# Feed-forward constants of the next layer in three small buffers, fetched ahead of the big weight pieces

## What was changed

The buffer `fvb` becomes three: `fvo` (2 columns, of which the output bias is read), `fvl` (3 columns, linear biases) and `fvg` (3 columns, gate biases), each with a semaphore of its own. In layers 1 to 5, `fvg` is issued in slot 10, behind the last GELU of the layer before; `fvl` in slot 15, behind its last product; `fvo` and `w2` in slot 16, behind its last update. The four attention pieces move to slot 17, and in every slot `reload` now comes ahead of `spread`. `running(layer)` picks the same layers as the tests that it replaces. The readers wait for the buffer that they read.

```diff
-        fva, fvb = sb("lt_fva", [P, 2]), sb("lt_fvb", [P, 7])
+        fva, fvo, fvl, fvg = [sb("lt_fv" + n, [P, k]) for n, k in (("a", 2), ("o", 2), ("l", 3), ("g", 3))]
...
+        def running(layer):
+
+            return not isinstance(layer, int) or 0 < layer < DEPTH
...
                 def reload(layer, s):
-                    later = not (isinstance(layer, int) and layer == 0)
-                    if s == 16:
+                    later = running(layer)
+                    if s == 17:
                         for j in range(GJ):
                             sp.wait_ge(wlow, layer * GJ + (j + 1))
                             load_group(sp, layer + 1, j)
...
+                    if later and s == 10:
+                        sp.wait_ge(fgd, layer * (3 * NP))
+                        load_columns(sp, fvg, "lt_fv", layer, 6, fvgld)
+                    if later and s == 15:
+                        sp.wait_ge(fhd, layer * (3 * NP))
+                        load_columns(sp, fvl, "lt_fv", layer, 3, fvlld)
                     if later and s == 16:
                         sp.wait_ge(fx, layer * (4 * NP))
-                        load_columns(sp, fvb, "lt_fv", layer, 2, fvbld)
+                        load_columns(sp, fvo, "lt_fv", layer, 2, fvold)
                         sp.wait_ge(fy, layer * NP)
                         load_columns(sp, w2, "lt_w2", layer, 0, w2ld)
 
                 def slot(L, s):
                     u1 = unit(L, s - 1)
+                    if not isinstance(L, int) or L < DEPTH:
+                        reload(L, s)
                     if u1:
                         spread(u1)
-                    if not isinstance(L, int) or L < DEPTH:
-                        reload(L, s)
...
                 def gelus(c):
                     if c[1] == 0:
-                        act.wait_ge(fvbld, c[0] * 16 + 16)
+                        act.wait_ge(fvgld, c[0] * 16 + 16)
...
                 def product(c, k):
                     o, n = DB[k]
+                    if c[1] == 0 and k == 0:
+                        dve.wait_ge(fvlld, c[0] * 16 + 16)
...
                 def update(c):
+                    if c[1] == 0:
+                        dve.wait_ge(fvold, c[0] * 16 + 16)
```

More of the change, by code:

```diff
@@ L558, in local_transformer_phase @@
         whigh, wlow, w1high, w1low = [sem("lt_" + n) for n in ("whigh", "wlow", "w1high", "w1low")]
-        w1ld, w2ld, fvald, fvbld, qsld, tabd, ipad, ist = [sem("lt_" + n) for n in (
-            "w1ld", "w2ld", "fvald", "fvbld", "qsld", "tabd", "ipad", "ist")]
+        w1ld, w2ld, fvald, fvold, fvlld, fvgld, qsld, tabd, ipad, ist = [sem("lt_" + n) for n in (
+            "w1ld", "w2ld", "fvald", "fvold", "fvlld", "fvgld", "qsld", "tabd", "ipad", "ist")]
         wrld, wold = [[sem(f"lt_{n}{j}") for j in range(GJ)] for n in ("wrld", "wold")]
@@ L602, in high_up @@
             act.wait_ge(w1ld, layer * 16 + 16)
-            if not isinstance(layer, int):
+            if running(layer):
                 act.wait_ge(fa, layer * (3 * NP))
@@ L626, in _ @@
                 load_columns(sp, fva, "lt_fv", 0, 0, fvald)
-                load_columns(sp, fvb, "lt_fv", 0, 2, fvbld)
+                load_columns(sp, fvo, "lt_fv", 0, 2, fvold)
+                load_columns(sp, fvl, "lt_fv", 0, 3, fvlld)
+                load_columns(sp, fvg, "lt_fv", 0, 6, fvgld)
                 sp.wait_ge(ist, 16)
@@ L1026, in gelus @@
                         into = PT_ if k == 1 else F_
-                        nc.scalar.activation(gl[0:n, k, :], into[0:n, :], ACT.Gelu, bias=fvb[0:n, 4 + k:5 + k]).then_inc(fgd, 1)
+                        nc.scalar.activation(gl[0:n, k, :], into[0:n, :], ACT.Gelu, bias=fvg[0:n, k:k + 1]).then_inc(fgd, 1)
                     nc.scalar.preload_act_table_set("natural_log_exp_and_others")
@@ L1037, in slot @@
                         gelus(c)
-                    if s == 15 and not isinstance(L, int):
+                    if s == 15 and running(L):
                         high_up(act, L)
@@ L1163, in product @@
                     upto_pair(dve, fy, pair(c[0], c[1] - 1))
-                    nc.vector.scalar_tensor_tensor(out=hh[0:n, k, :], in0=F_[0:n, :], scalar=fvb[0:n, 1 + k:2 + k],
+                    nc.vector.scalar_tensor_tensor(out=hh[0:n, k, :], in0=F_[0:n, :], scalar=fvl[0:n, k:k + 1],
                                                    in1=gl[0:n, k, :], op0=ALU.add, op1=ALU.mult).then_inc(fhd, 1)
                 def update(c):
+                    if c[1] == 0:
+                        dve.wait_ge(fvold, c[0] * 16 + 16)
                     upto_pair(dve, fy, c)
@@ L1172, in update @@
                             x = X[lo:lo + 64, b * XS + sh:b * XS + sh + T]
-                            nc.vector.scalar_tensor_tensor(out=x, in0=F_[lo:lo + 64, i * T:(i + 1) * T], scalar=fvb[lo:lo + 64, 0:1],
+                            nc.vector.scalar_tensor_tensor(out=x, in0=F_[lo:lo + 64, i * T:(i + 1) * T], scalar=fvo[lo:lo + 64, 0:1],
                                                            in1=x, op0=ALU.add, op1=ALU.add).then_inc(fx, 1)
@@ L1216, in slot @@
                         update(c)
-                dve.wait_ge(fvbld, 16)
+                dve.wait_ge(fvlld, 16)
                 stream(dve, slot, 16)
```

## The computation

```python
B, T, DIM, DEPTH, HEADS, DIM_HEAD, WINDOW = 8, 256, 128, 6, 16, 64, 32
def attn_layer(x, Wqkv, qs, ksc, Wo):      # l2norm(q)*qs, l2norm(k)*ksc, rotary, windows of 32 looking one back
    ...
def ffn_layer(x, g, bln, W1, b1, W2, b2):
    mu = x.mean(-1, keepdims=True)
    var = ((x - mu) ** 2).mean(-1, keepdims=True)
    xn = (x - mu) / jnp.sqrt(var + 1e-05) * g + bln
    hg = xn @ W1 + b1
    a, gate = jnp.split(hg, 2, -1)
    return a * jax.nn.gelu(gate, approximate=False) @ W2 + b2
for i in range(DEPTH):
    x = attn_layer(shift_tokens(x), Wqkv[i], q_scale[i], k_scale[i], Wo[i]) + x
    x = ffn_layer(shift_tokens(x), ln_g[i], ln_b[i], W1[i], b1[i], W2[i], b2[i]) + x
```

## Baseline

| | |
|---|---|
| time, median of 3 runs | 4600.66 us (4590.76 to 19783.13) |
| profiled execution: time, span | 4586.64 us, 4584.8 us |
| TensorE matmul (PE) busy | 3930.7 us (86%) |
| VectorE (DVE) busy | 3447.9 us (75%) |
| ScalarE (ACT) busy | 3181.8 us (69%) |
| GpSimd (POOL) busy | 2675.5 us (58%) |
| mean granted TensorE clock | 0.927 |
| `fvb` loads | 12 of 3.5 KB, median 5.4 us from issue to landing |
| attention weight pieces (`wraw`) | 56 of 384 KB, median 5.1 us |

### Profiler output for the unedited kernel

The page is one execution under the profiler, slowest core; times in us unless marked ns, Lnnn a source line. Parts: engine busy times, 40 slices in busy tenths (PEclk is TensorE's granted clock), DMA queues, the critical chain, the costliest instruction groups (busy, mean ns, idle before and its releaser), DMA issues. The chain is left out here.

```text
span 4584.8 us, 169015 instructions
## 1 busy us (share of the span) xinstructions
PE 3930.7 (86%) x64144; PEld 2859.6 (62%) x64144; DVE 3447.9 (75%) x6675; ACT 3181.8 (69%) x10347; POOL 2675.5 (58%) x2513
## 2 busy tenths in 40 slices
PE   7957969998989989899864896999898998989986
PEld 3423437776766767677643664777676776767764
DVE  1131149998989989899843665999898998989984
ACT  3433438887878878788741433888787887878874
POOL 0100137776767767677620333777676776767762
PEclk8978979999999999999985987999999999999997
DMA  1101114343333433334310001434343343333431
GB/s 56 61 8 53 58 47 120 99 107 101 103 103 93 107 103 101 101 94 110 101 38 4 1 0 41 120 104 105 98 106 102 97 107 103 100 105 93 107 105 40
DMA packets 545918, 378.55 MB, mean 83 GB/s; under 512 B 29120, under 2 KB 529600, under 8 KB 542784
## 3 DMA queue, kind: packets, MB, share of 16 engines
q1 hardware_dynamic: 545104, 367.56, 29.1%
HBM read 265.37 MB, written 102.11 MB: 80 GB/s over the span
## 5 line engine op out<-in xcount | busy, mean ns | idle before, releaser
L1250 POOL TENSOR_TENSOR lt_t<-lt_t 128x512 f32<-128x512 f32 x768 | 972.1, 1287 | 734.1 <-DVE lt_t L1088 734.1
L990 ACT ACTIVATE lt_pb<-lt_pb,lt_mx 128x64 f32<-128x64 f32 x3072 | 1023.4, 344 | 0.0
L1256 POOL TENSOR_TENSOR lt_t<-lt_t,lt_rn 128x512 f32<-128x512 f32 x768 | 811.1, 1077 | 121.5 <-DVE lt_rn L1116 121.0
L49 PE MATMUL ps<-lt_wh,lt_xh 128*128 128x512 f32 (+1 forms) x1536 | 590.7, 385 | 153.8 <-DVE lt_t L1088 63.0
L972 ACT ACTIVATE lt_qkT<-ps 128x512 f32<-128x512 f32 x768 | 458.8, 597 | 215.1 <-PE ps L792 215.1
L990 ACT ACTIVATION_READ_ACCUMULATOR lt_pb<-lt_pb,lt_mx 128x1 f32 x3072 | 606.3, 197 | 0.0
L1099 DVE TENSOR_REDUCE lt_ss<-lt_sq 128x8 f32<-128x512 f32 x768 | 520.5, 678 | 19.8 <-ACT lt_sq L967 16.2
L51 PE MATMUL ps<-lt_wh,lt_xl 128*128 128x512 f32 (+1 forms) x1536 | 528.3, 344 | 7.1 <-issue 7.1
L1094 DVE TENSOR_TENSOR lt_t<-ps,lt_tab 128x512 f32<-128x512 f32 x768 | 522.3, 680 | 5.9 <-PE ps L792 4.7
L50 PE MATMUL ps<-lt_wl,lt_xh 128*128 128x512 f32 (+1 forms) x1536 | 526.6, 343 | 0.0
L1088 DVE TENSOR_TENSOR lt_t<-ps,lt_tab 128x512 f32<-128x512 f32 x768 | 523.5, 682 | 2.9
(11 more groups left out here) (196 smaller groups left out, 7993.0 us busy)
## 6 DMA issues: line engine op xcount, KB each, us to landing
lt_vw<-v_scratch SPq DMA_DIRECT2D x768, 256.0 KB, 4.1
v_scratch<-lt_vv SPq DMA_DIRECT2D x384, 256.0 KB, 2.1
lt_wraw<-in_lt_wqkv SPq DMA_DIRECT2D x56, 384.0 KB, 5.1
moe_cbc<-comb_scratch SPq DMA_DIRECT2D x16, 1024.0 KB, 6.9
moe_w<-in_moe_w SPq DMA_DIRECT2D x32, 256.0 KB, 2.8
lt_wo<-in_lt_wo SPq DMA_DIRECT2D x48, 128.0 KB, 4.0
lt_w<-in_lt_w SPq DMA_DIRECT2D x12, 341.0 KB, 4.2
lt_w<-in_lt_w SPq DMA_DIRECT2D x12, 192.0 KB, 5.1
```

Of the source, the lines that this page charges most:

```text
L49: nc.tensor.matmul(out, lh, rh, start=start, stop=False)
L990: ins = nc.scalar.activation(p, p, ACT.Exp, bias=mx[:, par, c:c + 1], accum_out=sm[:, par, c:c + 1])
L1250: nc.gpsimd.tensor_tensor(o, o, t2[:, t, :], ALU.add).then_inc(padd[t], 1)
L1256: nc.gpsimd.tensor_tensor(o, o, rn[:, u[1] % 2, 8 * t:8 * t + 8].unsqueeze(2).to_broadcast([P, 8, DH]), ALU.mult).then_inc(qkd[t], 1)
```

## On the chip

The edit saved 3.2% of the run time.

| | before | after |
|---|---|---|
| time, median | 4605.91 us (4 runs) | 4454.26 us (4 runs, 4451.72 to 4459.85) |
| ratio, 95% interval | | 0.9683 (0.9654 to 0.9713) |
| span of the profiled execution | 4584.8 us | 4450.4 us |
| mean granted TensorE clock | 0.927 | 0.942 |

The change makes the kernel 3.2% faster: by the ratio 146 us of 4605.91 (132 to 159 by its interval). The highest of the times before, 19783.13 us, is a single outlier and is left out of the ratio; without it the median before is 4600.66 us, 146.4 us above that after.

A forecast was written before the change was run, and what follows sets the result against it. The prediction took late-issued constants, stopping the whole pipeline at layer boundaries, as the bound: 4586 to 4600 us before, less 140 us (between 137 and 150), plus some us for a following wait, gives 4455 us, range 4432 to 4488 us.

The forecast's parts named there:

- What held the boundary: Layer boundaries: ScalarE waits at the first GELU for late-issued constants, 136.8 us in 10 waits, stopping the whole pipeline.
- What made the constants late: Boundary shown: the constants' load is issued at 1054.09, behind four weight pieces, and lands about 5 us later.
- Which part of the change was needed: SyncE's order: gate biases issued seven slots ahead of their reader, linear biases two; the moved waits should delay nothing.
- The sum: Ten boundaries: gain between 137 and 150 us, taken as 140 us from 4586 to 4600 us before.
- 137 us, ScalarE's waits: First GELUs of layers: the waits taken away are worth at least 10 x 13.7 = 137 us.
- 150 us, VectorE's lost time: Two windows holding the stall: gain at most 10 x (43.0 - 28.0) = 150 us at VectorE's undisturbed rate.
- the low clock: TensorE resuming after the stall at clock 0.78: the difference between the 137 and 150 us bounds.
- some us for waits that show up behind the first: Behind the removed wait: some us allowed for another wait, place not named, leading to about 4455 us.
- The way to the other side: Boundaries: next values meet 1.5 MB of pieces, weight transposes wait, all 13.7 us and more given back, about 4610 us.

## Review

### Why the prediction was right

The forecast was 4455 us with a range of 4432 to 4488; 4454.26 us were measured. That the two agree to 1 us is luck, since the runs of the kernel before alone lie between 4590 and 4616 us, but for one outlier; that the gain was foreseen at about 140 us and measured at 146 is not. Point by point:

**What held the boundary.** The prediction had ScalarE, and with it the whole pipeline, waiting at the first GELU of a layer for feed-forward constants that are issued too late. That is the main cause of the gain, shown from both sides. In the kernel before, these waits were 136.8 us in 10; in the kernel after there are none, and the time fell by 146 us by the ratio of runs (132 to 159). When the constants of the gate alone were early and those of the linear half stayed behind the weight pieces, 103.2 us of waiting in 10 came back on VectorE, and the kernel took 4549.59 us.

**What made the constants late.** The prediction named the four weight pieces (1.5 MB together) that are issued ahead of them and left it there. They are the smaller part. With the constants issued ahead of the pieces, but still behind the attention values of the unit, which SyncE waits for, stores, and loads again as windows (`spread`), the waits were 94.5 us in 10 and the kernel took 4571.76 us, so the pieces made up 4.2 of 13.7 us each. The larger part is the place in SyncE's order behind `spread`. One boundary of the kernel before, VectorE and SyncE:

```profile
1039.20 1.98 DVE L1173 SCALAR_TENSOR_TENSOR X<-ps,lt_fvb,X 64x256 f32<-64x256 f32 x4
...
1040.75 1.46 SPq L738 DMA_DIRECT2D lt_vw<-v_scratch  x2
...
1047.31 0.68 DVE L1139 COPY lt_vv<-ps 128x512 f32<-128x512 f32 x1
...
1048.02 0.36 SPq L733 DMA_DIRECT2D v_scratch<-lt_vv  x1
1050.16 1.26 SPq L738 DMA_DIRECT2D lt_vw<-v_scratch  x2
```

The last update, which frees the buffer, ended at 1041.18 us, but SyncE stood at the wait for the next unit's values and the round trip of their store, and began on the weights at 1051.68 only the earlier trace rows. The Trainium skill, in "DMA: Bandwidth & Descriptors", section "Anatomy of one DMA — SWDGE (gpsimd) path", says that DMA engines wait on no semaphore and that the issuing sequencer does so before it dispatches. The trace agrees: the load left 12.9 us after its own release (1041.18 to 1054.09), behind a wait and issues that belong to other transfers.

**Which part of the change was needed.** The prediction reasoned from the split and the early issue, and took the new order (the weights ahead of the values in each of SyncE's slots) as harmless. Each of the two suffices: with one buffer and the new order alone the kernel took 4455.45 us, with three buffers and the old order 4461.71 us, against 4454.26 us with both. They remove the same wait, so their gains don't add. One buffer suffices because its last reader is through in time: in that kernel's trace the last update ended at 1037.60, the load was issued at 1039.00 and was there when ScalarE came at 1042.32; in all, 5.8 us of waiting were left.

**The sum.** The prediction put the gain between 137 us, ScalarE's waits, and 150 us, VectorE's lost time, with the low clock as the difference, and took 140 us. VectorE's waits, first before, then after, ahead of the products and ahead of the update behind the attention:

```profile
DVE lt_hh L1164 <- PE ps L51: 198.3, 52, 15.4
...
DVE X L1145 <- PE ps L864: 19.0, 7, 8.0
...
DVE lt_hh L1178 <- PE ps L51: 51.8, 52, 6.0
...
DVE X L1157 <- PE ps L876: 26.5, 10, 8.1
```

Those ahead of the products fell by 146.5 us. The step from the first GELU's table load to the first product took 6.02 us before at the boundary shown (1059.30 to 1065.32) and takes 5.08 us after (1041.14 to 1046.22); over the ten boundaries it is 9.3 us less, beside the 136.8, together 146.1. In that step before, TensorE ran at a granted clock of 0.51 after 12.8 us of idleness (the 0.78 in the prediction is the mean of a longer window), and a matmul of 512 columns took 0.58 to 0.79 us; after, the clock is 1.00 and the same matmuls take 0.39 to 0.50 us. The Trainium skill, in "TensorE: Matmul & The Clock Gate", section "What's actually happening", has idleness as the state with the clock halved and says that activity releases it; the two traces agree. In the profiled pair the gain falls short of the lower bound of 137 us, however: the spans differ by 134.4 us, since VectorE's idle time outside the products grew by some 12 us, 7.5 of it ahead of the update behind the attention and 3.7 at taking the values (52.4 to 56.1 us). What lengthened these was not followed further. The prediction had allowed some us for waits that show up behind the first, without naming one. By the runs the gain is 146 us (132 to 159), which doesn't decide on the bound.

**The way to the other side.** The prediction's adverse case was that the next values meet 1.5 MB of pieces in the DMA engines. The meeting takes place: the window loads behind it are issued 4.22 us after their store (1052.42 to 1056.64) instead of 2.14 us (1048.02 to 1050.16), and the DMA engines were busy for 0.95 of the 6.4 us from 1047.60. But next to nobody waits for it. The transposes of the attention weights, which wait for the windows three slots later, stood 14.1 us in all without a named releaser, against 13.5 us before; of these, 0.5 us in three waits lie some 15 us behind a layer's first GELU. The longer waits ahead of the update behind the attention all lie more than 130 us away from the first GELUs, so they aren't this meeting.

### What to carry to other kernels

When a small load is late, look first at what stands before it in the issuing engine's program: here 1.5 MB of bulk transfers cost 4.2 us at each boundary, and a wait that belonged to other data left 9.45 us, which fell to 0.6 us once the load was issued ahead of that wait too. Moving the issue ahead of that wait, or giving the early readers a buffer of their own that comes free earlier, each brought the whole gain here, so the cheaper one is enough. Every reader near the boundary needs its constants in time: with only the first one served early, the second one, 5 us later, stalled in its place, and the kernel took 4549.59 us, which gives back some two thirds of the gain.

### What the runs showed of the hardware that was not expected

A load of these constants, 1 to 3.5 KB, took between 2.6 and 7.5 us to land in these runs, and the longer medians go with 1.5 MB of weight pieces issued just ahead of it. Behind the four pieces the medians were 5.4 us (the whole buffer of 3.5 KB, kernel before), 6.0 us (the output bias, with the split alone) and 5.7 us (linear and output biases, with only the gate biases early). Without the pieces just ahead they were 3.5 and 4.3 us for the whole buffer (ahead of the pieces only, and the order alone) and 3.1 to 4.1 us for the three small ones with the whole change. From their issue behind the pieces to the start of their reader, the linear biases of 1.5 KB took 5.1 to 7.8 us.
